# Attention scores as three f32r products of split q and k, in place of f32 products

**Profile.** One profiled execution on the slowest core, in us unless ns is written; L12 is line 12 of the kernel. 1 busy time (PEld: TensorE's weight loads), 2 busy tenths in 40 slices (PEclk: granted clock), 3 DMA queues, 4 the chain that ended last, 5 costly groups with the idle time before them and its releaser, 6 DMA issues.

```text
span 679.5 us, 16337 instructions
## 1 busy us (share of the span) xinstructions
PE 641.8 (94%) x4716; PEld 421.5 (62%) x4717; DVE 468.1 (69%) x1756; ACT 417.5 (61%) x1139; POOL 194.0 (29%) x317
## 2 busy tenths in 40 slices
PE   5999999997799999999999799999889999999995
PEld 3666777776575656565656376666656565666653
DVE  5563554456648887777777688888757676767675
ACT  3433443366447676868676666766666777777772
POOL 1054000067010037600000056666667690000000
PEclk9999999999889999999999899999999999999999
DMA  9981111012920001100000011111112100000001
GB/s 297 290 255 52 40 40 46 28 39 81 376 69 2 1 26 52 51 9 0 0 0 0 19 41 47 53 46 49 33 37 55 52 0 0 0 0 0 1 18 46
DMA packets 47857, 38.23 MB, mean 56 GB/s; under 512 B 4867, under 2 KB 41539, under 8 KB 47686
## 3 DMA queue, kind: packets, MB, share of 16 engines
q1 hardware_dynamic: 44310, 31.20, 15.3%
q0 software_dynamic: 3072, 6.30, 3.2%
q10 hardware_dynamic: 432, 0.20, 0.1%
HBM read 25.35 MB, written 12.33 MB: 55 GB/s over the span
## 4 chain that ended last, share of the span: by engine, by line
PE 67%; DVE 14%; issue 7%; ACT 5%; POOL 3%; DMA 2%; DVEq 1%; SPq 0%; POOLq 0%; ACTq 0%
PE bank L400 11%; PE bank L415 11%; PE bank L452 10%; PE bank L352 7%; PE bank L373 5%; PE bank L470 5%; DVE sm L1042 4%; ACT sm L994 3%; PE bank L724 3%; PE bank L711 3%; PE bank L709 2%; POOL xn L1406 2%; PE bank L748 2%; DVE hst L1020 2%; PE bank L738 2%
## 5 line engine op out<-in xcount | busy, mean ns | idle before, releaser
L555 ACT ACTIVATE pr<-sm,nmax 128x128 f32<-128x128 f32 (+3 forms) x272 | 149.9, 552 | 26.9 <-DVE nmax L615 25.7
L615 DVE CUSTOM_DVE_ANT_0 sm<-bank,maskw 128x128 f32<-128x128 f32 (+3 forms) x272 | 121.3, 488 | 16.9 <-issue 13.2
L635 DVE SCALAR_TENSOR_TENSOR resid<-bank,rinv,resid 128x128 f32<-128x128 f32 x272 | 76.4, 344 | 62.5 <-PE bank L470 50.9
L561 ACT ACTIVATE prT<-bank 128x512 f32<-128x512 f32 x100 | 58.3, 583 | 82.5 <-PE bank L415 82.4
L415 PE MATMUL bank<-ident,pr 128*128 128x128 f32 x680 | 97.4, 280 | 5.4 <-DVE prT L430 3.1
L415 PEld LDWEIGHTS bank<-ident,pr 128*128 128x128 f32 x680 | 74.6, 142 | 39.4 <-issue 18.9
L400 PE MATMUL bank<-kT,qT 64*64 64x128 f32 (+3 forms) x1024 | 91.9, 451 | 0.0
L452 PE MATMUL bank<-prT,vv 128*64 128x128 f32 (+3 forms) x512 | 76.0, 439 | 0.0
L724 PE MATMUL bank<-wreg,hT 128*128 x496 | 69.5, 283 | 3.4 <-DVE moe_rows L1052 2.8
L452 PEld LDWEIGHTS bank<-prT,vv 128*64 128x64 f32 x512 | 31.7, 136 | 55.0 <-issue 55.0
L724 PEld LDWEIGHTS bank<-wreg,hT 128*128 128x128 f32 x496 | 60.1, 191 | 8.4 <-issue 5.3
(11 more groups left out here) (199 smaller groups left out, 1073.4 us busy)
## 6 DMA issues: line engine op xcount, KB each, us to landing
moe_rows<-sorted SPq DMA_DIRECT2D x62, 64.0 KB, 1.8
made<-moe_rows SPq DMA_DIRECT2D x62, 64.0 KB, 1.6
sorted<-zeros SPq DMA_DIRECT2D x1, 2560.0 KB, 15.8
wreg<-in_L_ffn_W_dram SPq DMA_DIRECT2D x1, 2048.0 KB, 9.9
wreg<-in_L_ffn_b_dram SPq DMA_DIRECT2D x1, 2048.0 KB, 14.3
wreg<-in_L_ffn_w_gate_dram SPq DMA_DIRECT2D x1, 1792.0 KB, 8.8
wreg<-in_L_ffn_w_up_dram SPq DMA_DIRECT2D x1, 1792.0 KB, 13.0
wreg<-in_L_ffn_w_down_dram SPq DMA_DIRECT2D x7, 256.0 KB, 7.6
```

Source lines behind the costliest of these rows:

```text
L555: nc.scalar.activation(pr[:, par, h, q_off(qt):q_off(qt) + n], sm[:, qt % 2, h, 0:n], ACT.Exp, bias=nmax[:, par, c:c + 1], scale=-1.0, acc ...
L561: copy_turned(A, g, lambda d, s: nc.scalar.activation(d, s, ACT.Copy)).then_inc(A.tc[g], 1)
L615: nc.vector.tensor_tensor_reduce(sm[:, qt % 2, h, 0:n], scores_at(qt, h), maskw[:, T - n:T], A.scale, 3e38, ALU.add, ALU.min, nmax[:, par, ...
L635: ins = nc.vector.scalar_tensor_tensor(t, out_bank(A, h)[:, bass.ts(qt, P)], rinv[:, 2 * qt + h:2 * qt + h + 1], t, ALU.mult, ALU.add)
```

**Old kernel.**

| what | value |
|---|---|
| median of 3 runs | 687.12 us (686.89 to 687.16) |
| the profiled execution's own time, its span | 681.25 us, 679.5 us |
| TensorE (PE) busy | 641.8 us, 94% of the span |
| VectorE (DVE) busy | 468.1 us, 69% |
| ScalarE (ACT) busy | 417.5 us, 61% |
| GpSimd (POOL) busy | 194.0 us, 29% |
| score matmuls (L400), x1024 | 91.9 us busy, 11% of the chain that ended last |
| mean granted TensorE clock | 0.989 |

**Reference program.**

```python
x = L0_attn_x                                    # 4 x 512 x 128
xn = layernorm(x)
x = x + attn0(xn) + moe0(xn)
xn = layernorm(x)
x = x + attn1(xn) + moe1(xn)

def attn0(x):                                    # one head of 128
    Q, K, V = x @ Wq.T + bq, x @ Wk.T + bk, x @ Wv.T + bv
    score = where(causal, Q @ K.T / sqrt(128), -inf)
    return softmax(score) @ V

def attn1(x):                                    # 16 heads, 64 for q, k and v
    q, k, v = [einsum('ntc,hdc->nhtd', x, w) for w in (w_q, w_k, w_v)]
    a = where(causal, einsum('nhtd,nhsd->nhts', q, k) / 8, -inf)
    y = einsum('nhts,nhsd->nthd', softmax(a), v)
    return y.reshape(n, t, -1) @ w_o
# moe0: routed top 1 of 7 and a shared expert; moe1: top 2 of 8; hidden 512
```

**Patch.** q and k each go to SBUF as two f32r parts: ScalarE writes the high part from the bank (rounded to f32r, with the bias in the first attention), and VectorE writes the low part, bank (plus bias) minus high part. The scores are the sum of three f32r products, high x high, high x low and low x high, for each head on a tile of 64 rows and 128 columns (128x128 in the first attention) in place of four f32 tiles of 64x64. The parts have one buffer where q and k had two. VectorE's two subtractions stand at the head of its part of the unit, and the scores (and in the first attention the v projection, which overwrites bank 0) wait for them. A semaphore that nothing waited for in the second mixture of experts is dropped.

```diff
--- before.py
+++ after.py
@@ -170,8 +170,7 @@
         pos1 = sb("pos1", [P, 2, NT], I32)
 
 
-        qT = sb("qT", [P, 2, T])
-        kT = sb("kT", [P, 2, T])
+        qk_parts = sb("qk_parts", [P, 2, 2, T], F32R)
         vv = sb("vv", [P, 2, QT, P])
         sm = sb("sm", [P, 2, 2, T])
         pr = sb("pr", [P, 2, 2, PW])
@@ -273,6 +272,7 @@
                 self.pv = sem(f"a{n}_v_projected")
                 self.q = sem(f"a{n}_q_copied")
                 self.k = sem(f"a{n}_k_copied")
+                self.low = sem(f"a{n}_low_parts")
                 self.v = sem(f"a{n}_v_copied")
                 self.s = sem(f"a{n}_scores")
                 self.sm = sem(f"a{n}_masked")
@@ -296,10 +296,10 @@
                 self.xe = sem(f"m{n}_rows_copied")
                 if n == 0:
                     self.g = sem("m0_gate")
+                    self.h = sem("m0_hidden")
                     self.sg = sem("m0_silu")
                     self.xl = sem("m0_rows_low_parts")
                 self.u = sem(f"m{n}_up")
-                self.h = sem(f"m{n}_hidden")
                 self.ht = sem(f"m{n}_hidden_turned")
                 self.hte = sem(f"m{n}_hidden_copied")
                 self.dn = sem(f"m{n}_down")
@@ -361,7 +361,7 @@
             if between is not None:
                 between()
             if A.H == 1:
-                pe.wait_ge(A.q, u + 1)
+                pe.wait_ge(A.low, 2 * u + 1)
             elif isinstance(u, int) and u == 0:
                 pe.wait_ge(A0.res, B)
             elif isinstance(u, int) and u == 1:
@@ -379,8 +379,7 @@
 
         def pe_scores_wait(pe, A, u, qt):
             if qt == 0:
-                pe.wait_ge(A.q, u + 1)
-                pe.wait_ge(A.k, u + 1)
+                pe.wait_ge(A.low, 2 * u + 2)
             elif qt == 1:
                 if A.H == 1:
                     pe.wait_ge(A.v, u + 1)
@@ -389,16 +388,11 @@
 
         def pe_scores(pe, A, u, par, qt):
             n = (qt + 1) * P
-            if A.H == 1:
-                mm = nc.tensor.matmul(scores_at(qt, 0), qT[:, par, bass.ts(qt, P)], kT[:, par, 0:n], start=True, stop=True)
-            else:
-
-                for half in range(2):
-                    for h in range(2):
-                        d = slice(h * A.DK, (h + 1) * A.DK)
-                        q = slice(qt * P + half * 64, qt * P + half * 64 + 64)
-                        mm = nc.tensor.matmul(scores_at(qt, h)[half * 64:half * 64 + 64, :], qT[d, par, q], kT[d, par, 0:n],
-                                              start=True, stop=True)
+            for k, (q_part, k_part) in enumerate(((0, 0), (0, 1), (1, 0))):
+                for h in range(A.H):
+                    d = slice(h * A.DK, (h + 1) * A.DK)
+                    mm = nc.tensor.matmul(scores_at(qt, h), qk_parts[d, 0, q_part, bass.ts(qt, P)], qk_parts[d, 1, k_part, 0:n],
+                                          start=(k == 0), stop=(k == 2))
             mm.then_inc(A.s, 1)
 
         def pe_turn(pe, A, u, par, g):
@@ -534,15 +528,14 @@
 
 
         def act_qk(act, A, u, par):
-            for dst, done, sent, col in ((qT, A.pq, A.q, bq_col), (kT, A.pk, A.k, bk_col)):
+            for n, (done, sent, col) in enumerate(((A.pq, A.q, bq_col), (A.pk, A.k, bk_col))):
                 act.wait_ge(done, u + 1)
-                if not isinstance(u, int) or u >= 2:
-                    act.wait_ge(A.s, QT * (u - 1))
-                src = bank[0 if done is A.pq else 1][:, :]
+                if not isinstance(u, int) or u >= 1:
+                    act.wait_ge(A.s, QT * u)
                 if A.H == 1:
-                    ins = nc.scalar.activation(dst[:, par, :], src, ACT.Identity, bias=col[:, :])
+                    ins = nc.scalar.activation(qk_parts[:, n, 0, :], bank[n][:, :], ACT.Identity, bias=col[:, :])
                 else:
-                    ins = nc.scalar.activation(dst[:, par, :], src, ACT.Copy)
+                    ins = nc.scalar.activation(qk_parts[:, n, 0, :], bank[n][:, :], ACT.Copy)
                 ins.then_inc(sent, 1)
 
         def act_exp(act, A, u, par, qt):
@@ -604,6 +597,17 @@
                 ins = nc.vector.tensor_copy(vv[:, par, :, :], src)
             ins.then_inc(A.v, 1)
 
+        def dve_low(dve, A, u):
+
+            for n, (sent, col) in enumerate(((A.q, bq_col), (A.k, bk_col))):
+                dve.wait_ge(sent, u + 1)
+                high = qk_parts[:, n, 0, :].bitcast(F32)
+                if A.H == 1:
+                    ins = nc.vector.scalar_tensor_tensor(qk_parts[:, n, 1, :], bank[n][:, :], col[:, :], high, ALU.add, ALU.subtract)
+                else:
+                    ins = nc.vector.tensor_tensor(qk_parts[:, n, 1, :], bank[n][:, :], high, ALU.subtract)
+                ins.then_inc(A.low, 1)
+
         def dve_mask(dve, A, u, par, qt):
             n = (qt + 1) * P
             dve.wait_ge(A.s, QT * u + qt + 1)
@@ -652,6 +656,8 @@
 
             nb = (b + 1) % B
             np_ = nb % 2
+            if lead:
+                dve_low(dve, A, u + 1)
             if A.H == 2 and second is not None:
                 second()
             if lead:
@@ -670,6 +676,7 @@
                 dve_add(dve, A, u, b)
 
         def dve_lead(dve, A, between=()):
+            dve_low(dve, A, 0)
             dve_v(dve, A, 0, 0)
             for qt in range(QT):
                 dve_mask(dve, A, 0, 0, qt)
```

**Effect.** The edit cost 1.1% of the run time.

| | before | after |
|---|---|---|
| median | 687.0 us (685.45 to 687.16, 4 runs) | 693.19 us (692.6 to 694.62, 4 runs) |
| ratio, 95% interval | | 1.011 [1.0073, 1.0146] |
| a later session, both on one chip | 684.77 us (11 runs) | 694.06 us (6 runs), ratio 1.0136 [1.0107, 1.0165] |
| profiled execution: time, span | 681.25, 679.5 us | 692.6, 690.8 us |
| PE, DVE, ACT busy | 641.8, 468.1, 417.5 us | 642.8, 512.4, 415.9 us |

The change makes the kernel 6 to 9 us slower.

The account below looks back on a forecast made before the run. TensorE was taken to bind the second attention, 32 units of 11.20 us. About -2.5 us from 28 units and +1.5 us from the first four and the lead took 687.0 us to 686 us, range 681 to 695.

Parts of the forecast that it names:

- Scores in f32r are cheaper: Second attention: three f32r passes replace four f32 ones, so the 512-column scores fall from 1.02 us to about 0.86.
- Only the gain behind VectorE's second copy of turned blocks counts: Second attention's unit: TensorE's last transposes nearly wait for that copy, so only the 512-column scores' gain counts, about -0.16 us.
- the late addition: Second attention's unit: VectorE's second subtraction delays the second head's addition by 0.17 us, of which the transposes feel 0.09.
- All 28 later units are like the middle one: Second attention after the first four units: net -0.07 to -0.1 us in each of 28 units, about -2.5 us.
- The first pair and the lead: First four units, with the routing, and the lead: VectorE is on the chain, so the subtractions cost about +1.5 us.
- The first attention is hidden: First attention: it runs beside GpSimd's gathers, which hide it; no size given.
- Slower if 64-row tiles don't run side by side: Likeliest slower case: 512-column scores take 1.6 us, +0.6 in each of 32 units, 706 us; slower by over 0.2%: 0.31.

**Why the prediction was wrong.**

Main cause: the two subtractions of 128x512 that VectorE does at the head of every unit. With them left out, and products, tiles and single buffers kept, the kernel took 681.88 us beside 683.38 of the kernel before (ratio 0.9973); with them it took 1.1 to 1.4% more than before. They cost 0.05 us in the middle units, where VectorE had 2.15 us of pause, and about a microsecond wherever that pause was already in use. The measured 693.19 us lies inside the range that was given (681 to 695 us), but the kernel became slower where it was expected to become a little faster.

- **Scores in f32r are cheaper.** Right in direction, and the tiles of two heads do run side by side. The 512-column scores were expected to fall from 1.02 to 0.86 us and fell to 0.89. (Three products at the 0.265 us that the prediction read for one would make 0.80; its 0.86 comes from no row.) But the four score stretches of a unit fell from 2.64 to 2.50 us only: those of 128 and 256 columns together rose from 0.81 to 0.89. The Trainium skill ("FP8 and Floating Point Precision", TensorE Precision Notes) states four passes for a true f32 product; the score stretches of before agree: 4 x 128 columns more cost 1.02 - 0.81 = 0.21 us at the full 2.4 GHz.
- **Only the gain behind VectorE's second copy of turned blocks counts, and the late addition takes a part of it.** The mechanism was right, the terms were mis-sized. In all units looked at, the last transposes start 0.14 to 0.15 us behind the end of that copy, so of the 0.09 us that the 384-column scores gain nearly all is lost in waiting. The 512-column scores behind it gave 0.13 us where 0.16 was expected. One term was missing: the 128-column scores ahead of the copy got longer, and VectorE's masks, and with them the copy, come 0.07 us later. That leaves a unit of 11.13 us without the subtractions. The late addition costs 0.05 us on top, not 0.09, and at the first transposes, not at the last: ahead of the masks VectorE now stands idle for 0.17 us, which takes up the delay. So a middle unit took 11.17 to 11.21 us where it had been 11.20 and 0.07 to 0.10 less was expected. Over pairs 1 to 3 this is -0.14 us in 11 units; -2.5 us had been expected from 28 units.
- **All 28 later units are like the middle one.** This is the step that failed. At the start of pairs 5 and 6 ScalarE loads a table for 1.28 us ahead of its copy of q. Before, nothing waited for that. Now VectorE's subtractions wait for q and k, and its addition for them: both units took 12.44 us. With the load moved out of the loop they took 11.2, and the kernel 691.47 us beside 694.06. In the last pair VectorE's pause held the addition of the gathered rows, which now stands behind the subtractions: 11.83 us, twice. At the return from the experts the chain of waits runs from GpSimd's last step through VectorE, and from there to the v copy it takes 2.52 us where it took 1.38. Sum: 2.5 + 1.3 + 1.1 = 4.9 us where nothing was expected. The Trainium skill ("ScalarE: Activation LUTs", What ACT_TABLE_LOAD costs) puts a switch at 1283 ns for the load and about 1380 ns for a drain. The load's 1.28 us is in the trace; of the drain nothing is seen, since q's copy starts 0.01 us behind the load and taking the load out gave 1.25 us a time.
- **The first pair and the lead cost 1.5 us.** The mechanism was right, the size was too small: in the lead the two subtractions stand on the chain of waits for 1.17 us, and the first pair took 2.88 us more. Without the subtractions the first pair took 65.69 us in place of 70.98; 3.5 us of this are the subtractions, 1.1 to 1.2 us in each of three units where VectorE's routing work fills its pause, and about 1.5 us is a stretch of lower clock, which the first pair has before and after the change (granted 0.79 from 199 to 207 us) and doesn't have in the kernel without the subtractions (1.00).
- **The first attention is hidden.** In part. Its last v copy came 4.8 us later (162.60 for 157.78 us), the second attention's first one only 2.1 us later. But the chain of waits of the changed kernel runs through the first attention there, and that of the kernel before through GpSimd's gathers and a load. With the first attention as before the ratio to the kernel before was 1.0108 [1.0054, 1.0161], against 1.011 and 1.0136 for the whole change: its price in the whole, between nothing and some 2 us, stays open.
- **Slower if 64-row tiles don't run side by side.** They do (0.89 us, not 1.6), so this rival was the wrong one: the kernel became slower by another way, which the prediction had as a term of +1.5 us.

What stays open: of the 11.3 us between the spans, 2.1 us lie ahead of the second attention and about 1.8 us inside the second experts, whose code is not touched. Without the subtractions 1.17 and 0.95 us of these were still there, so not all of it is theirs; about 1 us ahead of the second attention belongs to a stretch of lower clock, of which below. The times differ by 6.2 and 9.3 us, so part of the 11.3 belongs to the execution that was profiled. Single buffers weren't run alone; by the order of TensorE's program q and k of the next unit are projected only after this unit's scores, so the second buffer had nothing to hold apart, and the kernel with single buffers and no subtractions was faster than before.

**What to carry to other kernels.**

An idle stretch read from one unit of a loop is slack in that unit only; before work is moved into it, look at every unit that differs (first, last, loop entry, behind another stage) for what already lives there. Work put at the head of an engine's part makes all that follows inherit its inputs' lateness: here a table load that had been hidden became a wait of 1.25 us through a subtraction of 0.69 us. And a cheaper matmul in a chain of short ones is worth what the unit as a whole gives back (0.07 us), not what its own stretch shows (0.13 us): here the next transposes followed another engine's copy, which had hardly moved. Where two profiles are subtracted stage by stage, look at the granted clock of each stage first: one stretch at the lower level was worth 1.0 to 1.5 us here, as much as one of the effects looked for.

**What the runs showed of the hardware.**

Three f32r products of two heads on 64x128 tiles cost no fewer microseconds than f32 on 64x64 tiles where they are short: 128 and 256 columns together 0.89 against 0.81 us, 384 columns 0.72 against 0.81, 512 columns 0.89 against 1.02.

TensorE's granted clock fell to the lower level (1.2 GHz) mostly for some 4 us at a time, at a few places in every kernel, and not at the same ones: of two profiles of the changed kernel one has such a stretch from 509.5 to 513.5 us (granted 0.57, its unit 12.61 us), the other has 1.00 there (its unit 11.21 us). From 24 to 29 us, in the shared expert's matmuls, this is the kernel before, then the kernel after, then after with the first attention as before (columns: busy us and instructions of each engine, granted clock, DMA share, GB/s):

```profile
24.00:29.00 5.00, 5.00 (x21) 2.85 (x21) 2.48 (x8) 1.20 (x2) 0.00 (x0) 1.00 1.20 290
```

```profile
24.00:29.00 5.00, 5.00 (x8) 2.02 (x9) 1.43 (x5) 1.19 (x2) 0.00 (x0) 0.66 1.20 290
```

```profile
24.00:29.00 5.00, 5.00 (x22) 3.01 (x22) 2.29 (x7) 1.19 (x2) 0.00 (x0) 1.00 1.19 290
```

TensorE is busy throughout in all three, but pairs of 512-column matmuls that take 1.02 us in the first take 1.72 and 1.91 us in the second. The routed experts' first down projection then came at 73.91 us, against 72.75 and 72.98: about 1 us for one such stretch. It is in all six profiles with the changed first attention, also without the subtractions and with f32 scores, and in neither of the two with the first attention as before; what brings it is open.
